# The mask of the band lead added by TensorE in PSUM, with one maximum for two halves

**Profiler page.** The page is one execution under the profiler, slowest core; times in us unless marked ns, Lnnn a source line. Parts: engine busy times, 40 slices in busy tenths (PEclk is TensorE's granted clock), DMA queues, the critical chain, the costliest instruction groups (busy, mean ns, idle before and its releaser), DMA issues. The chain is left out here.

```text
span 646.9 us, 11990 instructions; the slowest of 8 cores (640.2 to 646.9 us)
## 1 busy us (share of the span) xinstructions
PE 559.2 (86%) x4507; PEld 346.4 (54%) x4507; DVE 440.9 (68%) x1308; ACT 299.5 (46%) x543; POOL 186.3 (29%) x282
## 2 busy tenths in 40 slices
PE   1599859999999999999999998879896499889694
PEld 0367524455555555555555554556663366657563
DVE  3567779889999778787566751274568698952750
ACT  1234405565656666666676666133341134445331
POOL 2566611111141411312211676233473000000241
PEclk9989958999999999999999999599998599998697
DMA  3459959606029554000000000000045600000001
GB/s 100 124 140 173 82 38 78 130 3 130 2 59 210 129 140 118 3 1 2 2 2 3 2 3 1 1 0 1 11 121 142 178 3 3 4 4 1 1 18 57
DMA packets 42594, 35.91 MB, mean 56 GB/s; under 512 B 15028, under 2 KB 40440, under 8 KB 42536
## 3 DMA queue, kind: packets, MB, share of 16 engines
q1 hardware_dynamic: 39227, 33.30, 26.6%
q10 hardware_dynamic: 1773, 1.67, 0.9%
q0 software_dynamic: 1536, 0.17, 0.2%
HBM read 19.13 MB, written 5.43 MB: 38 GB/s over the span
## 5 line engine op out<-in xcount | busy, mean ns | idle before, releaser
L1023 DVE TENSOR_REDUCE full_maxes<-full_pM 116x1 f32<-116x444 f32 (+12 forms) x421 | 221.5, 567 | 55.1 <-PE full_pM L897 29.9
L1012 ACT ACTIVATE full_probs<-full_pS 116x696 f32<-116x696 f32 (+4 forms) x320 | 185.2, 628 | 121.8 <-PE full_pS L940 100.4
L894 PE MATMUL full_pM<-full_k_local,full_q_local 117*116 117x401 bf16 (+10 forms) x352 | 118.3, 347 | 3.0 <-DMA full_q_local<-q_parts 1.5
L956 PE MATMUL full_pO<-full_probs,v_far 116*32 116x348 f32 (+4 forms) x1280 | 107.5, 407 | 0.1
L940 PE MATMUL full_pS<-full_q_local,full_k_local 120*116 120x348 bf16 (+4 forms) x512 | 104.8, 282 | 3.0 <-ACT full_probs L1012 2.4
L894 PEld LDWEIGHTS full_pM<-full_k_local,full_q_local 117*116 117x116 bf16 x352 | 43.8, 129 | 64.1 <-DVE full_maxes L1023 52.4
L940 PEld LDWEIGHTS full_pS<-full_q_local,full_k_local 120*116 120x116 bf16 (+1 forms) x512 | 58.5, 131 | 21.5 <-ACT full_probs L1012 11.0
L1375 ACT ACTIVATE band_probs<-band_pS 128x1024 f32<-128x1024 f32 (+2 forms) x40 | 37.7, 942 | 49.8 <-PE band_pS L1311 49.6
L1386 DVE CUSTOM_DVE_ANT_0 band_pM<-band_pM,mask_q 128x256 f32<-128x256 f32 (+1 forms) x138 | 52.6, 436 | 9.5 <-issue 8.6
L1310 PE MATMUL band_pS<-mask_k,identb 128*128 128x256 bf16 (+2 forms) x160 | 37.2, 275 | 6.7 <-DMA band_q_op<-band_max_parts 6.7
L956 PEld LDWEIGHTS full_pO<-full_probs,v_far 116*32 116x32 f32 (+1 forms) x1280 | 25.3, 108 | 32.1 <-issue 26.6
(11 more groups left out here) (215 smaller groups left out, 894.6 us busy)
## 6 DMA issues: line engine op xcount, KB each, us to landing
full_k_local<-k_parts SPq DMA_DIRECT2D x24, 200.5 KB
full_q_local<-q_parts SPq DMA_DIRECT2D x48, 72.5 KB
band_k_op<-band_parts_apart SPq DMA_DIRECT2D x18, 116.0 KB, 2.3
band_q_op<-proj_b_parts SPq DMA_DIRECT2D x12, 116.0 KB, 2.4
band_q_op<-band_parts_apart SPq DMA_DIRECT2D x12, 116.0 KB, 2.3
k_extra<-proj_a_parts SPq DMA_DIRECT2D x12, 111.0 KB, 6.6
full_k_local<-const_k_fixed SPq DMA_DIRECT2D x4, 300.8 KB
x_mid<-in_L_attn_a_x SPq DMA_DIRECT2D x1, 1160.0 KB
```

The source lines that it names most:

```text
L894: mm = pe.matmul(bank[0:QW, 0:p.width], queries(s, h, p.tile * QW, QW, rows), keys(h, p.key, p.width, rows), start=True, stop=not p.diagonal)
L956: mm = pe.matmul(pO[VW * h:VW * (h + 1), unit.lo:unit.width], v_sb[0:rows, unit.tile, g * HG + h], probs[0:rows, u % 2, h, unit.lo:unit.wi ...
L1012: act.activation(probs[0:rows, u % 2, 2 * pair:2 * pair + 2, unit.lo:unit.width], pS[0:rows, pair, :, unit.lo:unit.width], ACT.Exp).then_i ...
L1023: dve.reduce_max(maxes[:, p.turn, row, p.part:p.part + 1], bank[0:QW, 0:p.width], AX.X).then_inc(ring_read, 1)
```

**Old kernel.**

| what | value |
| --- | --- |
| median of 3 runs | 646.11 us (643.56 to 690.59) |
| profiled execution, its own time | 648.75 us |
| span of the profile (slowest core) | 646.9 us |
| cores' spans | 640.2 to 646.9 us |
| TensorE (PE) matmuls busy | 559.2 us, 86% |
| VectorE (DVE) busy | 440.9 us, 68% |
| ScalarE (ACT) busy | 299.5 us, 46% |
| DVE busy in the slice 485 to 501 us, and in the next | 8 and 6 tenths |
| PE busy in the same two slices | 6 and 4 tenths |
| granted PE clock in the same two slices | 8 and 5 tenths |

**Task.**

```python
x = x + attn_a(layernorm(x))   # 16 heads of 16, causal, ALiBi bias, T = 2048, B = 4, C = 256
x = x + ffn(layernorm(x))
x = x + attn_b(layernorm(x))   # band: local attention, window 64
x = x + ffn(layernorm(x))

# attn_b, for each block of 64 queries and the 192 keys around it
scores = einsum('bnxhd,bnyhd->bnhxy', q, kb)
band = abs(y_idx[None, :] - x_idx[:, None] - w) <= w
scores = where(band & in_bounds, scores, -inf)
probs = softmax(scores)        # needs the maximum of each query's row
attn = einsum('bnhxy,bnyhd->bnxhd', probs, vb)
```

**Modification.** In the lead alone, TensorE first writes the mask of a half into PSUM (the identity times the mask, bf16) and adds queries by keys to it. VectorE takes the maximum straight from PSUM: one instruction for both halves of a piece, or two in the four pieces that end in the short last tile. The piece's memset and its add-and-maximum are gone there. The mask of the queries is kept in bf16 everywhere, so the pieces of groups 1 to 3, whose instructions stay as they were, read it in bf16 too; 256 bytes a partition are set aside behind it.

```diff
-            def piece_into(bank, g, h, t):
+            def piece_into(bank, g, h, t, masked=False):
                 for a in range(2):
                     rows, cols = q_rows(t + a), k_cols(t + a)
-                    mm = pe.matmul(bank[0:rows, 2 * P * a:2 * P * a + cols],
-                                   q_op[0:NPROD, g * HG + h, (t + a) * P:(t + a) * P + rows],
-                                   k_op[0:NPROD, g * HG + h, (t + a) * P:(t + a) * P + cols], start=True, stop=True)
+                    part = bank[0:rows, 2 * P * a:2 * P * a + cols]
+                    if masked:
+                        pe.matmul(part, identb[:, 0:rows], mask_q[:, band_edge(t), a, 0:cols], start=True, stop=False)
+                    mm = pe.matmul(part, q_op[0:NPROD, g * HG + h, (t + a) * P:(t + a) * P + rows],
+                                   k_op[0:NPROD, g * HG + h, (t + a) * P:(t + a) * P + cols], start=not masked, stop=True)
                 mm.then_inc(ring_ready, 1)
...
-                piece_into(lead_bank(at), 0, *p)
+                piece_into(lead_bank(at), 0, *p, masked=True)
...
-            for at, p in enumerate(lead_pieces):
-                piece(lead_bank(at), at, 0, *p)
+            for at, (h, t) in enumerate(lead_pieces):
+                bank = lead_bank(at)
+                dve.wait_ge(ring_ready, at + 1)
+                if t + 1 < BT - 1:
+                    op = dve.reduce_max(maxes[:, 0, h, t:t + 2], bank.rearrange("p (a c) -> p a c", a=2), AX.X)
+                else:
+                    for a in range(2):
+                        rows, cols = q_rows(t + a), k_cols(t + a)
+                        op = dve.reduce_max(maxes[0:rows, 0, h, t + a:t + a + 1],
+                                            bank[0:rows, 2 * P * a:2 * P * a + cols], AX.X)
+                op.then_inc(ring_read, 1)
...
-        mask_q = sb("mask_q", [P, 3, 2, 2 * P])
+        mask_q = sb("mask_q", [P, 3, 2, 2 * P], BF16)
         mask_k = sb("mask_k", [P, 3, 2 * P], BF16)
+        sb("beyond_parts_first", [P, 64])
...
-        "band_q": np.stack([np.stack([band_q(t), band_q(t + 1)], 1) for t in (0, 2, BT - 2)], 1).astype(np.float32),
+        "band_q": np.stack([np.stack([band_q(t), band_q(t + 1)], 1) for t in (0, 2, BT - 2)], 1),
```

**After the run.** New time over old: 0.995, so faster.

| | before | after |
| --- | --- | --- |
| median of 20 runs each | 646.84 us | 643.66 us |
| lowest | 643.56 us | 640.76 us |
| span of the slowest core in the profile | 646.9 us | 644.2 us |
| cores' spans in the profile | 640.2 to 646.9 us | 637.1 to 644.2 us |
| DVE busy, instructions | 440.9 us, 1308 | 438.6 us, 1232 |

The ratio after to before is 0.995, with a 95% interval of 0.9932 to 0.9967: 3.2 us less (2.1 to 4.4 us). The change helps a little and is clear of noise, and far within 2%. Executions in which the cores of one die show a lower granted clock and take over 1% longer are counted in the medians, but in no ratio and no mean over the cores.

The account below looks back on a forecast made before the run. VectorE was taken as the limit of the band lead: 3.3 us less work there, minus 0.2 us for the later first piece and 0.3 us of waiting, gave a 2.8 us gain. Forecast 643.2 us, range 640.0 to 646.6 us.

Parts of the forecast that it names:

- step on the clock: In the lead, TensorE's clock halved from about 497 us on, with banks in hand; only last pieces make VectorE wait, 0.3 us.
- One maximum of 512 columns: In the lead's sixteen whole pieces, one maximum each on VectorE at 0.60 us, scaled by columns from 0.55 us for 464.
- The edge pieces: The lead's four edge pieces keep two maxima, of 256 and 136 columns, about 0.5 us a piece by column scaling.
- The first piece: At the start of the lead, with TensorE's matmuls doubled, the first piece comes 0.2 us later.
- The strongest way to a slower kernel: Clock falls early in the lead and TensorE becomes its limit: 16.8 us against 14.96, giving about 648.0 us.
- The gain passes to the end: What the lead loses should pull the scores and all behind them forward; net gain 2.8 us.
- The bf16 mask: In the later pieces VectorE reads the mask as bf16 instead of f32; no change counted.
- What a busier TensorE might add: A busier TensorE may hold its full clock longer, adding a little; no size given.

**Why the prediction held, but for its step on the clock.**

The lead is the stretch in which the maxima of head group 0 are made, in 20 pieces of one head and two query tiles each, ahead of all scores. The main cause of the 3.2 us is that VectorE alone sets the lead, and that its work there became shorter. The lead went from 14.95 us to 12.53 us, the median of the cores. With VectorE's new instructions and no mask from TensorE the lead took 11.83 us and the kernel came out 2.8 us below the kernel before (ratio 0.9956); with TensorE's doubled matmuls and VectorE's old instructions the lead stayed at 14.95 us and the ratio was 0.9999; with the mask in bf16 alone it was 1.0005.

- **The time.** 643.2 us was forecast and 643.66 us measured; a gain of 2.9 us on the 646.11 us known then, and 3.2 us (2.1 to 4.4) measured. That the two come so close is in part luck. Up to the end of the lead the changed kernel gained 2.1 us and not 2.8 (2.4 us in the lead, less 0.36 us for its later first maximum), and 0.7 us came from the stages behind it, where the prediction had only "a little".
- **One maximum of 512 columns, put at 0.60 us** from a maximum of 464 columns that let its follower start after 0.55 us. It measured 0.60 us. The VectorE page of the Trainium skill ("VectorE: DVE Perf Modes", "Rules for kernel authors") advises to "Minimize op *count*, not sems"; this case's traces agree, with 0.60 us for one maximum of 512 columns against 2 x 0.33 us for two of 256.
- **The edge pieces, put at 0.5 us each** by columns, measured 0.56 us (2.25 us for four). This term was undersized by 0.25 us in all: scaling by columns alone drops the part that doesn't shrink with the columns. One maximum of 512 columns takes 0.60 us from start to start and two of 256 take 0.66 us, so about 0.06 us each.
- **The first piece, put 0.2 us later.** From TensorE's first matmul of the lead to VectorE's first maximum it took 0.71 us instead of 0.56 us on core 1, where the clock was full both times, and 1.01 us instead of 0.57 us on core 2, where it had fallen. In the median of the cores it was 0.96 us instead of 0.60 us, so 0.36 us later.
- **The clock, the step that failed.** The prediction said that the clock was halved from about 497 us on, that TensorE would have banks in hand by then, and that only the last pieces could make VectorE wait, 0.3 us. I had read this on one core. In the kernel before, four of eight cores already had the low clock through the whole lead. In the changed kernel seven of eight started the lead at 0.50, after TensorE's idle stretch of 2.3 us ahead of it, and VectorE waited at the first pieces, 0.6 to 0.9 us in all and not 0.3: four matmuls at 0.21 us are 0.85 us a piece, more than the 0.60 us that VectorE takes. Then the clock rose to 1.00 and TensorE was out of the way, so the last pieces waited for nothing. How many cores start the lead at 0.50 differs from execution to execution: in the four kernels of the experiments, with the same work ahead of the lead, it was three, two, three and five of eight. Seven may be a bad draw, and the usual price smaller.
- **The strongest way to a slower kernel** was that TensorE becomes the limit of the whole lead at the half clock, with a lead of 16.8 us. Its mechanism was there, but only for the first microseconds: the clock rose while TensorE ran its doubled matmuls without gaps.
- **The gain passes to the end.** The store follows the lead after 2.2 us and the scores 3.9 us later, as before. In the kernel without TensorE's mask matmuls, the lead was 3.1 us shorter and the mean over the cores 3.5 us less, so what the lead lost arrived in the total.
- **The bf16 mask** was put at nothing, and did nothing (ratio 1.0005 with it alone).
- **What a busier TensorE might add** was called "a little". From the first scores to the end the changed kernel's median core was 0.6 us faster, and the clock rose sooner behind the first scores (0.75 instead of 0.63, the mean from 3 to 6 us behind them). With the doubled matmuls alone it was 0.67 there, this part was 0.2 us faster and the total did not move, so that the busier TensorE is the cause isn't shown.

Where VectorE's gain lies: old work 0.75 us a piece on average (two add-and-maximum instructions of about 0.45 us, overlapping, each with a read of its accumulator, and a memset), two plain maxima 0.66 us, one plain maximum 0.60 us. The old instructions start 0.39 and 0.38 us apart, as here on core 1 before the change:

```profile
491.50 0.47 DVE L1386 CUSTOM_DVE_ANT_0 band_pM<-band_pM,mask_q 128x256 f32<-128x256 f32 x1
491.89 0.14 DVE L1386 DVE_READ_ACCUMULATOR2_ANT band_maxes<- 128x1 f32 x1
491.89 0.46 DVE L1386 CUSTOM_DVE_ANT_0 band_pM<-band_pM,mask_q 128x256 f32<-128x256 f32 x1
491.97 0.06 DVE L1383 MEMSET band_held<- 128x1 f32 x1
492.27 0.14 DVE L1386 DVE_READ_ACCUMULATOR2_ANT band_maxes<- 128x1 f32 x1
492.27 0.46 DVE L1386 CUSTOM_DVE_ANT_0 band_pM<-band_pM,mask_q 128x256 f32<-128x256 f32 x1
```

In the lead that is 2.1 us for dropping the mask from VectorE (14.95 to 12.87 us, with one maximum a half) and 1.05 us for taking both halves at once (12.87 to 11.82 us), on cores with the full clock.

**What to carry to other kernels.**

When a stage is set by one engine without gaps, moving part of its work to an idle one pays what the first engine's own starts say, and the helper's price has to be taken at the clock that it has at that moment, on every core and not on one, and in more than one execution. Price a merged instruction by the distance between starts (0.60 us for a maximum here) rather than by its duration (0.69 us). After a shortening, check the stages around it too: with two maxima a piece a third of what the lead gained was lost between the store and the first scores. And when the total fits the forecast, add up the stages all the same: here 0.7 us too little in front of the lead's end and 0.7 us from behind it made the sum right.

**What the runs showed of the hardware.**

- TensorE's granted clock in the lead went with how densely it worked. With the mask matmuls it rose from 0.50 to 1.00 in the lead, or was at 1.00 from its start, and stayed there while there were pieces to make; with half as many matmuls it was at 0.50 at the end of the lead on every core, though on one core of the kernel without the mask matmuls it rose to 1.00 in between. A full clock in the lead did not reach the scores: in every kernel the first 3 us of scores ran at 0.50. Only the levels 0.50 and 1.00 last; values such as 0.86 are averages over a stretch. The Trainium skill ("TensorE: Matmul & The Clock Gate", "What's actually happening") names the same two levels, half and full of 2.4 GHz, which the traces here agree with.
- The plain maximum is a `tensor_reduce`, which the Trainium skill ("VectorE: DVE Perf Modes", "Rules for kernel authors") calls "the slowest DVE op". Here the measurement differs where the alternative is an add-and-maximum with an accumulator: 256 columns from PSUM cost 0.33 us from start to start as a plain maximum and 0.38 to 0.39 us in the old form, with a memset a piece besides.
- The store of the maxima, three transfers of 10 KB, took 3.8 to 4.8 us from issue to use in these kernels, with nothing changed in it. With one maximum a half it took 4.4 to 4.8 us, and there a transfer of 8 KB of instructions ran beside it on all eight cores; that this is the cause isn't shown.
